# Moving three sets of 128x128 transposes from the matrix engine to block transfers and VectorE in a one-core macaron block

## The chip, the cores and the metric

The kernel runs on one core of one Trainium2 chip. The metric is the device time of one execution in microseconds (us); lower is better. The engines are named as in the profile: PE is TensorE's matrix multiplies, PEld its weight loads, DVE is VectorE, ACT is ScalarE, POOL is GpSimd, SP is SyncE, which only issues transfers here.

## The reference, cut to what matters

The input is x of 2 batches, 512 rows, 256 columns, in float32. Three residual blocks follow one another:

```
x = x + 0.5 * ffn(layernorm(x))
x = x + attention(layernorm(x))
x = x + 0.5 * ffn(layernorm(x))        # same weights as the first
ffn(h)       = fwht(silu(h @ W1.T) * (h @ W3.T)) @ W2.T                 # hidden width 1024
attention(h) : a second layernorm with gamma and beta, then fused = h @ expand.T
               query, key (32 wide), local and value parts (linear * gelu(pre)), causal scores plus a position bias,
               probabilities = softmax(scores); out = concat(local, probabilities @ value) @ project.T
```

## The kernel before, in words

Everything stays on the chip between the blocks. The 512 rows of a batch are four tiles of 128 rows. For float32 accuracy each operand of a product is split into a high and a low half: ACT copies the value into the high half, DVE subtracts to get the low half, and PE multiplies three pairs of halves. So PE work comes in groups of three matmuls, all of them issued on line 1002 (`mm`).

A product needs its moving or stationary operand with the contracted dimension on the partitions, so normalized rows and softmax probabilities must be transposed. Before, PE does that in 128x128 blocks: `transposes` (L1042) for the normalized rows, and L1160 for the probabilities. They land in PSUM, from where ACT and DVE make the two halves (L622 and L845 for rows, L655 and L937 for probabilities).

The order of work is one list of steps, `STEPS`, which PE, ACT and DVE all walk through, each doing its own part of every step. A step is (kind, number, batch, tile). The kinds are:

- `t`: transposes of a tile of normalized rows. Set 0 is for the first FFN, 1 for attention, 2 for the second FFN
- `up`: a chunk of 128 hidden columns of an FFN, 24 matmuls with 512 columns. ACT applies silu to the first half (L571), DVE multiplies with the second (L811, the gate), ACT copies the high half (L578), DVE makes the low half (L817)
- `loc`, `val`: the same for attention's local and value parts, with gelu
- `had`, `down`: the folded W2 and the second product of an FFN; a `down` tile is added to the residual by DVE (L888, L897)
- `qk`, `score`: query and key rows, and the scores. After `qk` ACT writes two half tiles, SP copies them over to the other partitions (L431), ACT and DVE make the rows that PE reads (L583, L854). DVE turns scores into logits (L867), ACT exponentiates all four tiles of a batch (L597)
- `pt`: the transposed probabilities: tile i has i+1 blocks, so ten for each batch
- `vw`: value times projection (L660 and L941 make the halves)
- `out`: an attention output tile: six matmuls for the local part, then 3(i+1) for the probabilities; DVE adds it to the residual in two instructions (L888, L894)

PSUM has eight banks. Chunks use a ring of four. All other steps use `acc`, four banks in the order of the list `ACCS`: a step's first matmul waits (`bank_free`) until the step four places ahead of it in `ACCS` has been read out (`released_by`). For an `out` tile that means both of its residual additions. The ring works alike: a chunk waits for the gate of the chunk two before it.

The last product's high and low halves of a chunk are held back by one step: `pending` is the chunk whose halves are still to be made, and they are made after the next step's own work (`deferred`), or ahead of it.

SP is a queue too. Its transfers are issued in program order and each one's wait blocks all behind it: loads, then the copies of `qk` for both batches, then the outputs of both batches (L436).

Of the kernel before, what the change touches and what calls it, by code (L numbers as in the profile page):

```python
# [31 lines left out]
P = 128  # L32
B, S, D, H = 2, 512, 256, 1024
QK, EXP = D // 8, 2 * D
NT = S // P
# [34 lines left out]
def steps():  # L70

    def first_ffn():
        up, t = [tiles("up", 0, b, NC) for b in range(B)], [tiles("t", n, 1 - n) for n in range(B)]
        had = tiles("had", 0, 0)
        return (tiles("t", 0, 0) + up[0][:6] + t[0][:2] + up[0][6:7] + t[0][2:] + up[0][7:] + up[1][:EARLY - 1]
                + had[:2] + up[1][EARLY - 1:EARLY] + had[2:] + tiles("down", 0, 0) + up[1][EARLY:6] + t[1]
                + up[1][6:])  # L90

    def attention():

        down, out, t = tiles("down", 0, 1), tiles("out", 0, 0), [tiles("t", 2, 0), tiles("t", 1, 1)]
        loc, val, score, pt, vw = ([tiles(kind, 0, b, n) for b in range(B)] for kind, n in
                                   (("loc", KD), ("val", KD), ("score", NT), ("pt", NT), ("vw", NT)))
        return ([("qk", 0, 0, 0)] + down[:2] + score[0][:2] + down[2:3] + score[0][2:] + down[3:]
                + loc[0] + t[1] + val[0] + pt[0][:3] + [("qk", 0, 1, 0)] + loc[1][:1] + pt[0][3:] + vw[0]
                + out[:2] + score[1][:2] + out[2:3] + score[1][2:] + out[3:] + val[1] + pt[1] + loc[1][1:] + t[0][:2]
                + vw[1][:2] + t[0][2:] + vw[1][2:])  # L100

    def second_ffn():
        up, t = [tiles("up", 1, b, NC) for b in range(B)], tiles("t", 2, 1)
        return (up[0][:1] + tiles("out", 0, 1) + up[0][1:5] + t[:2] + up[0][5:6] + t[2:] + up[0][6:] + up[1][:1]
                + tiles("down", 1, 0) + up[1][1:] + tiles("down", 1, 1))

    return first_ffn() + attention() + second_ffn()


# [5 lines left out]

STATISTICS_AFTER = {("out", 0, 0, 0): (), ("out", 0, 0, 1): (), ("out", 0, 0, 2): (),
                    ("score", 0, 1, 1): (("out", 0, 0, 0), ("out", 0, 0, 1)), ("score", 0, 1, 3): (("out", 0, 0, 2),)}
QK_ROWS_AFTER = {("down", 0, 1, 0): 0, ("vw", 0, 0, 1): 1}


# [3 lines left out]
    return following[0] in ("up", "loc", "val", "t", "had", "pt", "vw")  # L124


def numbered(kinds):

    return {s: n for n, s in enumerate(s for s in STEPS if s[0] in kinds)}


GATES = numbered({"up", "loc", "val"})
NORMED = numbered({"t"})
ACCS = numbered({"t", "qk", "had", "down", "score", "pt", "vw", "out"})

SUMS = numbered({"down", "out"})
LAST = STEPS[-1]
# [15 lines left out]
def ring_end(s):  # L153

    return RING[s] + 2
# [44 lines left out]
def build_macaron(nc, x_d, w13_d, w2_d, expand_d, proj_d, const_d, gb_d, pos_d, out_d):  # L200
    with ExitStack() as ctx:
# [25 lines left out]
        WP = sb("proj_split", [P, EXP // P, 2, D], F32R)  # L227
        XT = sb("normed_T", [P, B, 2, KD, S], F32R)
        HID = sb("hidden_T", [P, HIDDEN_SLOTS, 2, S], F32R)
        QKS = sb("qk_rows", [P, 2, S], F32R)  # L230
        gated = sb("gated", [P, GATE_BUFS, S])
        outer = sb("outer_norm", [P, 2, D])
        normed = sb("normed", [P, NT, D])
# [46 lines left out]
        bias_ready, rel_ready, half_ready = sem("bias_ready"), sem("rel_ready"), sem("half_ready")  # L280
        warm_ready, table_ready = sem("warm_ready"), sem("table_ready")
        warm_done = sem("warm_done")
        pos_abs, pos_exp, pos_ln, pos_slope = sem("pos_abs"), sem("pos_exp"), sem("pos_ln"), sem("pos_slope")

        def logits(b, i):
# [39 lines left out]
        def affine_out(s):  # L325

            return acc_bank(s)[:, D:2 * D]

        def filled(s):

            return (ring_full, ring_end(s)) if s in RING else (acc_full, ACCS[s] + 1)

        def hidden(slot, part):
# [64 lines left out]
        @block.sync  # L398
        def _(sp):
            def load_x(b, t):  # L400
                sp.dma_start(X[:, b, t], x_d[b, t * P:(t + 1) * P, :]).then_inc(x_in[b][t], 16)

            def load_w13(c):
                if c >= 4:
                    sp.wait_ge(*w13_split(c - 4))
                sp.dma_start(w13_raw[:, c % 4], w13_d[c]).then_inc(w13_in[c], 16)

            for t in (0, 2):
                load_x(0, t)
# [16 lines left out]
            sp.dma_start(att_raw[:, KD * EXPAND_COLS:KD * EXPAND_COLS + EXP // P * D], proj_d).then_inc(proj_in, 16)  # L426
            for b in range(B):
# [106 lines left out]
        def _(act):  # L534
# [65 lines left out]
            def transposed_high(s):  # L600
# [14 lines left out]
                    src = affine_out(s)  # L615
                else:
                    act.wait_ge(*filled(s))
                    src = acc_bank(s)[:, 0:D]
# [11 lines left out]
            for s in STEPS:  # L630
# [20 lines left out]
                if kind == "pt":  # L651
                    act.wait_ge(*filled(s))
                    if b:
                        act.wait_ge(*filled(("out", 0, 0, i)))
                    nc.scalar.activation(PT[:, 0, 0:i + 1, i * P:(i + 1) * P],  # L655
                                         acc_bank(s)[:, 0:(i + 1) * P].rearrange("p (j q) -> p j q", q=P),
                                         ACT.Copy).then_inc(pt_hi, 1)
# [3 lines left out]
                if pending:  # L661
                    gate_high(pending)
                pending = s if kind in ("up", "loc", "val") else None
# [28 lines left out]
        def _(dve):  # L692
# [58 lines left out]
            def normed_free(s):  # L751

                n = NORMED[s]
                if n >= NT:
                    before = next(r for r in NORMED if NORMED[r] == n - NT)
                    dve.wait_ge(*filled(("t", 0, 0, s[3] | 1) if n < 2 * NT else before))

            def tile_statistics(kind, s):

# [72 lines left out]
            def transposed_low(s):  # L832
                _, f, b, i = s
                n = NORMED[s]
                if f == 1:
                    source = affine_out(s)
                else:
                    source = acc_bank(s)[:, 0:D]
# [64 lines left out]
                normalize("ffn0", 0, ("t", 0, 0, t))  # L903
            split_first_w13(0)

            pending = None
            shifted = set()
            for n, s in enumerate(STEPS):
# [25 lines left out]
                if kind == "pt":  # L934
                    dve.wait_ge(pt_hi, SOFT[s] + 1)
                    high, low = (PT[:, h, 0:i + 1, i * P:(i + 1) * P] for h in range(2))
                    nc.vector.tensor_tensor(low, acc_bank(s)[:, 0:(i + 1) * P].rearrange("p (j q) -> p j q", q=P),  # L937
                                            high.bitcast(F32), ALU.subtract).then_inc(pt_lo, 1)
# [4 lines left out]
                if pending:  # L943
                    gate_low(pending)
                pending = s if kind in ("up", "loc", "val") else None
                if s == ("up", 0, 0, 1):
                    first_statistics(1, range(NT))
                if s == ("up", 0, 0, 3):
# [51 lines left out]
        def _(pe):  # L1000
# [82 lines left out]
            warm_up(WARM_UP)  # L1083
            for s in STEPS:
                kind, f, b, i = s
                bank_free(s)
                if kind == "t" and s[:3] != ("t", 0, 0):
                    transposes(s)
# [139 lines left out]
```

## Time and profile before

| | before |
|---|---|
| median of 3 runs | 199.97 us (199.96 to 200.23) |
| profiled execution, its own time | 199.91 us |
| its span, first to last instruction | 198.2 us |
| granted TensorE clock, mean | 1.00 |
| DVE busy | 132.1 us (67%) |
| ACT busy | 96.2 us (49%) |

The profile is of one execution. An engine's busy time is the time in which one of its instructions ran. The chain that ended last is followed back from the last instruction: at each step to what released it, or to the instruction ahead of it on its engine. In the tables of instructions a line can be that of a helper, so the names of the tiles tell what is done.

### The profile page before, as it was taken

To read this page: it belongs to the slowest core of one execution; us is meant where nothing else is said; L and a number is where in the kernel's file an instruction comes from. 1 tells how busy PE (TensorE), PEld (TensorE's weight loads), DVE (VectorE), ACT (ScalarE), POOL (GpSimd) and SP (SyncE) were. 2 spreads that over 40 slices of the span, in tenths; PEclk is the share of its full clock that TensorE was granted. 3 is DMA by queue.
4 is the path that set the end of the run, shared out by engine and by line. 5 is a ranking of instruction groups with operands and counts; after the bars stand their busy time and mean duration, and the time that the engine had idled before them with its cause. 6 is when DMAs were issued, how large, how long until landed. Compare 5 with 4: busy or idle time off the path is not lost.

```text
span 198.2 us, 2981 instructions
## 1 busy us (share of the span) xinstructions
PE 193.2 (97%) x1033; PEld 163.5 (82%) x1033; DVE 132.1 (67%) x306; ACT 96.2 (49%) x189; POOL 51.5 (26%) x58
## 2 busy tenths in 40 slices
PE   7999999999999999999999999999999999999994
PEld 2698888888888888888899887998888888888894
DVE  3748777987869977688699686683863532355522
ACT  2468454869417762677775577213554101443200
POOL 4269795000469910399100200011000000000000
DMA  5990000062000020000200000000000011000011
GB/s 166 342 340 17 0 0 2 0 246 103 0 0 0 3 53 0 2 2 3 53 0 3 0 2 0 3 0 2 0 0 3 0 53 53 0 3 0 0 53 53
DMA packets 4830, 7.72 MB, mean 39 GB/s; under 512 B 848, under 2 KB 3280, under 8 KB 4560
## 3 DMA queue, kind: packets, MB, share of 16 engines
q1 hardware_dynamic: 4368, 7.15, 10.8%
q10 hardware_dynamic: 448, 0.39, 0.6%
q8 instruction: 8, 0.13, 0.3%
q14 instruction: 6, 0.05, 0.1%
HBM read 5.97 MB, written 1.05 MB: 35 GB/s over the span
## 4 chain that ended last, share of the span: by engine, by line
PE 94%; DVE 3%; DMA 1%; ACT 1%; issue 0%; DVEq 0%
PE ring L1002 55%; PE acc L1002 35%; PE acc L1042 2%; DMA residual<-x_in 1%; PE acc L1160 1%; DVE bn L733 1%; PE acc L1050 1%; DVE gated L811 0%; DVE hidden_T L817 0%; ACT hidden_T L578 0%; DVE mean_var L736 0%; DVE normed_T L841 0%; DVE residual L897 0%; ACT normed_T L620 0%; DVE normed_T L845 0%
## 5 line engine op out<-in xcount | busy, mean ns | idle before, releaser
L1002 PE MATMUL ring<-normed_T,w_split 128*128 128x512 f32 (+1 forms) x408 | 90.2, 379 | 0.3 <-DVE normed_T L841 0.3
L1002 PEld LDWEIGHTS ring<-normed_T,w_split 128*128 128x128 f32 x408 | 72.7, 188 | 14.3 <-issue 0.7
L571 ACT ACTIVATE gated<-ring 128x512 f32<-128x512 f32 x40 | 23.8, 598 | 52.3 <-PE ring L1002 51.8
L1002 PE MATMUL acc<-w_split,hidden_T 128*128 128x512 f32 (+1 forms) x247 | 45.4, 334 | 0.0
L1002 PEld LDWEIGHTS acc<-w_split,hidden_T 128*128 128x128 f32 x247 | 38.4, 189 | 5.6 <-DVE w_split L931 0.4
L811 DVE TENSOR_TENSOR gated<-gated,ring 128x512 f32<-128x512 f32 x34 | 23.4, 687 | 29.4 <-PE ring L1002 29.1
L817 DVE TENSOR_TENSOR hidden_T<-gated,hidden_T 128x512 fp32r<-128x512 f32 x32 | 22.9, 716 | 2.0 <-ACT hidden_T L578 1.7
L578 ACT ACTIVATE hidden_T<-gated 128x512 fp32r<-128x512 f32 x32 | 20.1, 628 | 6.0 <-DVE gated L811 5.5
L1002 PE MATMUL ring<-normed_T,expand_split 128*128 128x512 f32 x96 | 22.9, 392 | 0.0
L1002 PEld LDWEIGHTS ring<-normed_T,expand_split 128*128 128x128 f32 x96 | 17.7, 188 | 3.6
L888 DVE TENSOR_TENSOR residual<-residual,acc 128x256 f32<-128x256 f32 x24 | 10.0, 415 | 15.2 <-PE acc L1002 15.1
L459 POOL TENSOR_TENSOR rstd<-var_eps,minus_half 128x4 f32<-128x4 f32 x5 | 5.3, 1051 | 37.6 <-DVE var_eps L774 37.5
L1002 PE MATMUL acc<-proj_split,hidden_T 128*128 128x256 f32 x96 | 13.5, 286 | 0.0
L1002 PEld LDWEIGHTS acc<-proj_split,hidden_T 128*128 128x128 f32 x96 | 12.3, 190 | 0.3
L475 POOL TENSOR_SCALAR outer_norm<-residual,mean_var,rstd 128x256 f32<-128x256 f32 x8 | 12.1, 1515 | 0.2
L622 ACT ACTIVATE normed_T<-acc 128x256 fp32r<-128x256 f32 x20 | 7.6, 381 | 6.8 <-PE acc L1042 4.7
L845 DVE TENSOR_TENSOR normed_T<-acc,normed_T 128x256 fp32r<-128x256 f32 x20 | 8.4, 420 | 0.3
L1002 PE MATMUL acc<-w_prod_split,probs_T 128*128 128x256 f32 x60 | 8.5, 283 | 0.0
L597 ACT ACTIVATE raw<-raw,soft_stats 128x128 f32<-128x128 f32 (+3 forms) x8 | 4.5, 559 | 7.7 <-DVE soft_stats L867 7.7
L487 POOL TENSOR_TENSOR w_split<-raw,w_split 128x512 fp32r<-128x512 f32 x5 | 6.5, 1293 | 6.6 <-ACT w_split L547 5.3
L897 DVE TENSOR_TENSOR residual<-residual,acc 128x256 f32<-128x256 f32 x16 | 6.7, 420 | 2.1 <-PE acc L1002 1.6
L1002 PEld LDWEIGHTS acc<-w_prod_split,probs_T 128*128 128x128 f32 x60 | 7.8, 192 | 0.0
(91 smaller groups left out, 192.6 us busy)
## 6 DMA issues: line engine op xcount, KB each, us to landing
raw<-w_in SPq DMA_DIRECT2D x7, 256.0 KB, 4.0
w_raw<-expand_in SPq DMA_DIRECT2D x1, 1152.0 KB, 5.1
w_raw<-w_in SPq DMA_DIRECT2D x1, 1024.0 KB, 6.7
out<-residual SPq DMA_DIRECT2D x8, 128.0 KB, 1.7
residual<-x_in SPq DMA_DIRECT2D x6, 128.0 KB, 6.3
w_raw<-proj_in SPq DMA_DIRECT2D x1, 512.0 KB, 6.1
normed<-normed SPq DMA_DIRECT2D x4, 128.0 KB, 2.2
residual<-x_in ACTq DMA_DIRECT2D x2, 128.0 KB, 2.9
```

The costliest lines, as they stand in the source:

```text
L459: nc.gpsimd.tensor_tensor(rstd[:, c], ve[:, c], minus_half[:], ALU.pow).then_inc(rstd_ready, 1)
L475: nc.gpsimd.tensor_scalar(outer[:, t % 2], X[:, b, t], mv[:, c, 0:1], rstd[:, c:c + 1], ALU.subtract, ALU.mult).then_inc(outer_ready, 1)
L487: nc.gpsimd.tensor_tensor(W13[:, c, 1], w13_raw[:, c % 4], W13[:, c, 0].bitcast(F32), ALU.subtract).then_inc(pool_w13_lo, 1)
L571: nc.scalar.activation(gated[:, n % GATE_BUFS], ring_bank(s), ACT.Silu if s[0] == "up" else ACT.Gelu).then_inc(act_ready, 1)
L578: nc.scalar.activation(gate_dst(s, 0), product_tile(s), ACT.Copy).then_inc(gate_hi, 1)
L622: nc.scalar.activation(XT[:, b, 0, :, i * P:(i + 1) * P], src.rearrange("p (k m) -> p k m", k=KD), ACT.Copy).then_inc(xt_hi, 1)
L811: nc.vector.tensor_tensor(product_tile(s), gated[:, n % GATE_BUFS], ring_bank(s, 1), ALU.mult)\
L817: nc.vector.tensor_tensor(gate_dst(s, 1), product_tile(s), gate_dst(s, 0).bitcast(F32), ALU.subtract)\
L845: nc.vector.tensor_tensor(XT[:, b, 1, :, c], source.rearrange("p (k m) -> p k m", k=KD), XT[:, b, 0, :, c].bitcast(F32), ALU.subtract).the ...
L888: nc.vector.tensor_tensor(X[:, b, t], X[:, b, t], half, ALU.add).then_inc(x_half, 1)
L897: nc.vector.tensor_tensor(X[:, b, t], X[:, b, t], acc_bank(s)[:, 0:D], ALU.add).then_inc(x_done, 1)
L1002: return nc.tensor.matmul(out, stationary, moving, start=start, stop=stop)
```

## The change

Twenty-eight PE transposes leave PE: those of the probabilities of both batches (steps `pt`, 10 and 10) and those of the last normalization of batch 1 (steps `t`, set 2, batch 1: 8). For each of the three sets SP issues sixteen transfers. Each moves one 32x32 block position of all 128x128 tiles of the set from block row i, column j to block row j, column i of the buffer `staged` (runs of 32 elements, 128 bytes; 10 tiles for probabilities, 8 for rows). When all sixteen have landed, one DVE instruction transposes the 32x32 blocks of the whole set (`turn`) back into the buffer that they came from. ACT and DVE then make the halves from there and not from PSUM. The steps of a shuffled set keep their places for ACT and DVE; PE skips them, and they have no bank in `ACCS`.

The order changes too. The probabilities of batch 0 now alternate with the `vw` tiles, behind the first `loc` chunk of batch 1. Those of batch 1 move behind the first chunk of the second FFN, with the last two `vw` tiles, and a second chunk stands in front of that batch's `out` tiles. The last normalization of batch 1 moves between `down` tiles, and the first chunk of batch 1 no longer stands ahead of them. `HELD_THROUGH` lists steps over which the halves of a pending chunk are held back further.

```diff
-                + loc[0] + t[1] + val[0] + pt[0][:3] + [("qk", 0, 1, 0)] + loc[1][:1] + pt[0][3:] + vw[0]
-                + out[:2] + score[1][:2] + out[2:3] + score[1][2:] + out[3:] + val[1] + pt[1] + loc[1][1:] + t[0][:2]
-                + vw[1][:2] + t[0][2:] + vw[1][2:])
+                + loc[0] + t[1] + val[0] + [("qk", 0, 1, 0)] + loc[1][:1] + alternate(pt[0], vw[0])
+                + out[:2] + score[1][:2] + out[2:3] + score[1][2:] + out[3:] + val[1] + loc[1][1:] + t[0][:3]
+                + vw[1][:1] + t[0][3:] + vw[1][1:2])
     def second_ffn():
-        up, t = [tiles("up", 1, b, NC) for b in range(B)], tiles("t", 2, 1)
-        return (up[0][:1] + tiles("out", 0, 1) + up[0][1:5] + t[:2] + up[0][5:6] + t[2:] + up[0][6:] + up[1][:1]
-                + tiles("down", 1, 0) + up[1][1:] + tiles("down", 1, 1))
+        up, t, down = [tiles("up", 1, b, NC) for b in range(B)], tiles("t", 2, 1), tiles("down", 1, 0)
+        return (up[0][:1] + tiles("vw", 0, 1)[2:] + tiles("pt", 0, 1) + up[0][1:2] + tiles("out", 0, 1) + up[0][2:]
+                + down[:2] + t + down[2:] + up[1] + tiles("down", 1, 1))
...
+TURNED_AFTER = {("qk", 0, 1, 0): ("pt", 0, 0), ("up", 1, 0, 0): ("pt", 0, 1), ("down", 1, 0, 0): ("t", 2, 1)}
+HELD_THROUGH = alternate(tiles("pt", 0, 0), tiles("vw", 0, 0, NT - 1)) + tiles("t", 2, 0, NT - 1) + tiles("vw", 0, 1, 1)
+SHUFFLED = [("pt", 0, 0), ("pt", 0, 1), ("t", 2, 1)]
...
+            def shuffle(group):
+                n, tiles_in = SHUFFLED.index(group), shuffle_tiles(group)
+                if group[0] == "pt":
+                    sp.wait_ge(exp_ready, SOFT[(*group, NT - 1)] + 1)
+                else:
+                    sp.wait_ge(normed_ready, NORMED[(*group, NT - 1)] + 1)
+                if n:
+                    sp.wait_ge(turned, n)
+                for i in range(BLOCKS):
+                    for j in range(BLOCKS):
+                        r, c = slice(i * BLOCK, (i + 1) * BLOCK), slice(j * BLOCK, (j + 1) * BLOCK)
+                        sp.dma_start(staged[c, 0:tiles_in.shape[1], r], tiles_in[r, :, c])\
+                            .then_inc(blocks_moved[n], 16)
             for b in range(B):
+                if b and ("pt", 0, 0) in SHUFFLED:
+                    shuffle(("pt", 0, 0))
                 for which in range(2):
                     ...
+            for group in SHUFFLED[1:]:
+                shuffle(group)
...
+            def turn(group):
+                n, tiles_out = SHUFFLED.index(group), shuffle_tiles(group)
+                dve.wait_ge(blocks_moved[n], 16 * BLOCKS * BLOCKS)
+                nc.vector.transpose(tiles_out.rearrange("p m q -> p (m q)"),
+                                    staged[:, 0:tiles_out.shape[1]].rearrange("p m q -> p (m q)")).then_inc(turned, 1)
...
+                if s in TURNED_AFTER:
+                    turn(TURNED_AFTER[s])
...
-                if s == ("up", 1, 0, 3):
+                if s == ("up", 1, 0, 2):
                     ffn_normalize(1, 1)
```

## Rows read from the trace of the kernel before

**Rows 1.** The profile's page: busy time of each engine.

```profile
PE 193.2 (97%) x1033; PEld 163.5 (82%) x1033; DVE 132.1 (67%) x306; ACT 96.2 (49%) x189; POOL 51.5 (26%) x58
```

**Rows 2.** The chain that ended last: start us, us, what.

```profile
92.69 0.65 PE acc L1160 x6
93.34 1.38 PE acc L1002 x6
94.72 2.73 PE ring L1002 x12
97.45 0.44 PE acc L1160 x4
97.89 10.13 PE acc L1002 x82
...
113.49 1.09 PE acc L1160 x10
114.58 2.79 PE ring L1002 x12
...
118.85 0.69 DVE hidden_T L817
...
119.93 0.44 PE acc L1042 x2
120.37 1.59 PE acc L1002 x12
121.95 2.75 PE ring L1002 x12
124.70 6.47 PE acc L1002 x54
...
142.08 0.44 PE acc L1042 x4
...
184.20 11.32 PE acc L1002 x72
```

**Rows 3.** The timeline from 76 to 109 us, ACT: end of each batch's exponentials.

```profile
80.99 0.19 ACT L597 ACTIVATION_READ_ACCUMULATOR raw<-raw,soft_stats 128x1 f32 x1
...
108.47 0.19 ACT L597 ACTIVATION_READ_ACCUMULATOR raw<-raw,soft_stats 128x1 f32 x1
```

**Rows 4.** The same timeline, 97 to 104 us: DVE from the gate on, and PE's third output tile.

```profile
97.56 0.69 DVE L811 TENSOR_TENSOR gated<-gated,ring 128x512 f32<-128x512 f32 x1 [1.53 <-PE ring L1002]
...
98.56 0.69 DVE L937 TENSOR_TENSOR probs_T<-acc,probs_T 128x512 fp32r<-128x512 f32 x1 [0.31 <-ACT probs_T L655]
...
99.17 0.68 DVE L817 TENSOR_TENSOR hidden_T<-gated,hidden_T 128x512 fp32r<-128x512 f32 x1
...
99.76 0.75 DVE L941 TENSOR_TENSOR w_prod_split<-acc,w_prod_split 128x256 fp32r<-128x256 f32 x2
100.43 1.41 DVE L854 SCALAR_TENSOR_TENSOR qk_rows<-qk_rows,const,normed 128x512 fp32r<-128x512 f32 x2
...
102.87 0.48 DVE L894 SCALAR_TENSOR_TENSOR residual<-acc,soft_stats,residual 128x256 f32<-128x256 f32 x1
...
103.41 0.98 PE L1002 MATMUL acc<-proj_split,hidden_T 128*128 128x256 f32 x6
```

**Rows 5.** Groups by line and shape: busy us, mean ns.

```profile
L867 DVE CUSTOM_DVE_ANT_0 raw<-acc,position_bias 128x512 f32<-128x512 f32 x2 | 1.4, 686 | 0.0
...
L867 DVE CUSTOM_DVE_ANT_0 raw<-acc,position_bias 128x256 f32<-128x256 f32 x2 | 0.8, 420 | 0.0
```

**Rows 6.** Transfers: the page's part 6, and L431's durations of one issue in ns (min, median, max).

```profile
normed<-normed SPq DMA_DIRECT2D x4, 128.0 KB, 2.2
```

```profile
L431 SPq DMA_DIRECT2D normed<-normed x4: 462/491/514, 69.9 to 96.0; - x4
```

**Rows 7.** Queue of the transfers, 11 to 12 us: packets, MB, share of 16 engines.

```profile
q1 hardware_dynamic: 592, 0.35, 113.5%
```

**Rows 8.** The same, 71 to 72 us.

```profile
q1 hardware_dynamic: 120, 0.21, 92.4%
```

More of the change, by code:

```diff
@@ L124, in deferred, with shuffled @@
     return following[0] in ("up", "loc", "val", "t", "had", "pt", "vw")
+HELD_THROUGH = alternate(tiles("pt", 0, 0), tiles("vw", 0, 0, NT - 1)) + tiles("t", 2, 0, NT - 1) + tiles("vw", 0, 1, 1)
 def numbered(kinds):
     return {s: n for n, s in enumerate(s for s in STEPS if s[0] in kinds)}
+SHUFFLED = [("pt", 0, 0), ("pt", 0, 1), ("t", 2, 1)]
+BLOCK = 32
+BLOCKS = P // BLOCK
+def shuffled(s):
+    return s[:3] in SHUFFLED
 GATES = numbered({"up", "loc", "val"})
 NORMED = numbered({"t"})
-ACCS = numbered({"t", "qk", "had", "down", "score", "pt", "vw", "out"})
+ACCS = {s: n for n, s in enumerate(s for s in STEPS if s not in GATES and not shuffled(s))}
 SUMS = numbered({"down", "out"})
@@ L229, in build_macaron @@
         HID = sb("hidden_T", [P, HIDDEN_SLOTS, 2, S], F32R)
+        with nc.sbuf_tensor("staged_blocks", [P, sum(range(1, NT + 1)), P], F32) as staged:
+            pass
         QKS = sb("qk_rows", [P, 2, S], F32R)
+        sb("staged_rest", [P, sum(range(1, NT + 1)) * P - 2 * S])
         gated = sb("gated", [P, GATE_BUFS, S])
@@ L282, in build_macaron @@
         warm_done = sem("warm_done")
+        blocks_moved = [sem(f"blocks_moved{n}") for n in range(len(SHUFFLED))]
+        turned = sem("turned")
         pos_abs, pos_exp, pos_ln, pos_slope = sem("pos_abs"), sem("pos_exp"), sem("pos_ln"), sem("pos_slope")
@@ L327, in affine_out, with shuffle_tiles, transposed_probs @@
             return acc_bank(s)[:, D:2 * D]
+        def shuffle_tiles(group):
+            if group[0] == "pt":
+                m = P * sum(range(1, NT + 1))
+                return raw[:, group[2] * m:(group[2] + 1) * m].rearrange("p (m q) -> p m q", q=P)
+            return normed[:, :, :].rearrange("p t (k q) -> p (t k) q", q=P)
+        def transposed_probs(s):
+            source = logits(*s[2:]) if shuffled(s) else acc_bank(s)[:, 0:(s[3] + 1) * P]
+            return source.rearrange("p (j q) -> p j q", q=P)
         def filled(s):
+            if shuffled(s):
+                return turned, SHUFFLED.index(s[:3]) + 1
             return (ring_full, ring_end(s)) if s in RING else (acc_full, ACCS[s] + 1)
@@ L426, in _ @@
             sp.dma_start(att_raw[:, KD * EXPAND_COLS:KD * EXPAND_COLS + EXP // P * D], proj_d).then_inc(proj_in, 16)
+            def shuffle(group):
+                n, tiles_in = SHUFFLED.index(group), shuffle_tiles(group)
+                if group[0] == "pt":
+                    sp.wait_ge(exp_ready, SOFT[(*group, NT - 1)] + 1)
[8 more added lines that the diff above has]
+                            .then_inc(blocks_moved[n], 16)
             for b in range(B):
+                if b and ("pt", 0, 0) in SHUFFLED:
+                    shuffle(("pt", 0, 0))
                 for which in range(2):
@@ L617, in transposed_high @@
                     act.wait_ge(*filled(s))
-                    src = acc_bank(s)[:, 0:D]
+                    src = normed[:, i] if shuffled(s) else acc_bank(s)[:, 0:D]
                 if s[:3] == ("t", 0, 0):
@@ L655, in _ @@
                     nc.scalar.activation(PT[:, 0, 0:i + 1, i * P:(i + 1) * P],
-                                         acc_bank(s)[:, 0:(i + 1) * P].rearrange("p (j q) -> p j q", q=P),
+                                         transposed_probs(s),
                                          ACT.Copy).then_inc(pt_hi, 1)
@@ L660, in _ @@
                     nc.scalar.activation(VW[:, b, i, 0], acc_bank(s)[:, 0:D], ACT.Copy).then_inc(vw_hi, 1)
-                if pending:
+                if pending and s not in HELD_THROUGH:
                     gate_high(pending)
-                pending = s if kind in ("up", "loc", "val") else None
+                    pending = None
+                if kind in ("up", "loc", "val"):
+                    pending = s
                 if (kind, f, b) == ("up", 0, 0) and i + 4 < NC:
@@ L755, in normed_free @@
                     before = next(r for r in NORMED if NORMED[r] == n - NT)
-                    dve.wait_ge(*filled(("t", 0, 0, s[3] | 1) if n < 2 * NT else before))
+                    if shuffled(before):
+                        dve.wait_ge(xt_lo, n - NT + 1)
+                    else:
+                        dve.wait_ge(*filled(("t", 0, 0, s[3] | 1) if n < 2 * NT else before))
             def tile_statistics(kind, s):
@@ L837, in transposed_low @@
                 else:
-                    source = acc_bank(s)[:, 0:D]
+                    source = normed[:, i] if shuffled(s) else acc_bank(s)[:, 0:D]
                 dve.wait_ge(xt_hi, n + 1)
@@ L936, in _ @@
                     high, low = (PT[:, h, 0:i + 1, i * P:(i + 1) * P] for h in range(2))
-                    nc.vector.tensor_tensor(low, acc_bank(s)[:, 0:(i + 1) * P].rearrange("p (j q) -> p j q", q=P),
+                    nc.vector.tensor_tensor(low, transposed_probs(s),
                                             high.bitcast(F32), ALU.subtract).then_inc(pt_lo, 1)
@@ L942, in _ @@
                                             ALU.subtract).then_inc(vw_lo, 1)
-                if pending:
+                if pending and s not in HELD_THROUGH:
                     gate_low(pending)
-                pending = s if kind in ("up", "loc", "val") else None
+                    pending = None
+                if kind in ("up", "loc", "val"):
+                    pending = s
                 if s == ("up", 0, 0, 1):
@@ L1085, in _ @@
                 kind, f, b, i = s
+                if shuffled(s):
+                    continue
                 bank_free(s)
```

## The prediction

> **What bounds the kernel now.** I read the page first, then the chain in order of time, then the timeline around the steps that move. The page shows PE busy for 97% of the span, DVE for 67%, ACT for 49% [rows 1]. The chain is PE nearly throughout: what is taken from PE comes off the end, as long as PE never waits for what replaces it. The chain prices a transpose where it counts, on the path: six in 0.65 us, ten in 1.09, so 0.109 each (a transpose's own duration is longer, but they overlap). A chunk costs 2.73 us, a `vw` tile about 0.73 (six matmuls of 0.121 to 0.13) [rows 2].
>
> Two places are not PE's alone. From 97.56 to 103.35 us DVE works with one gap of 0.31: gate, probabilities of tile 3, low half of the chunk, four `vw` low halves, two query/key rows, two additions of `out` tile 0. They end at 102.87 + 0.48 = 103.35, and PE's first matmul of `out` tile 2, whose bank that addition frees, starts at 103.41 [rows 4]. PE comes there just as DVE is done. The second place is behind 117.37, where the chain leaves PE for DVE; between the end of the chunk (117.37) and the next (121.95) lie 4.58 us, and the eight transposes (0.87) and 24 matmuls (2.90) in it account for 3.77. So 0.81 is waiting [rows 2].
>
> **The removal.** 28 transposes of 0.109 are 3.05 us: 1.09, 1.09 and 0.87 for the three sets [rows 2]. That would be all, if nothing waited.
>
> **The transfers.** Sixteen issues on SP for each set. The trace has no transfer with runs of 128 bytes, so the price is bounded. An issue of the nearest transfer, SBUF to SBUF, takes 0.46 to 0.51 us and lands 2.2 us after its start [rows 6]; sixteen at 0.5 land 15 x 0.5 + 2.2 = 9.7 us after the first starts. That is the lower end, since a longer list of runs can only add. A set of probabilities has 16 x 32 x 10 = 5120 runs, 320 for each of 16 DMA engines. From 11 to 12 us 592 packets of 600 bytes on average took 1.135 x 16 = 18.2 us of the engines, 31 ns each [rows 7]; at that, 320 take 9.8 us, about 12 with the landing. The copies of 2 KB runs between SBUF partitions cost 0.924 x 16 / 120 = 123 ns a packet [rows 8]; that is the upper end, 39 us. I take the issue's pace, because the small-packet row is the nearer one and gives nearly the same: 10 to 12 us. By the page "DMA: Bandwidth & Descriptors", section Bandwidth, of the Trainium skill, the smallest packets cost about 10.5 ns each; as an estimate from that page a set would need 3.4 us of data movement, and the issues alone would set its time, which leaves the sum as it is. This trace shows only 31 ns for larger packets.
>
> When must they land? Batch 0's exponentials end at 81.18 [rows 3]. DVE comes to `turn` after the low half of the last `val` chunk, near 94.8, but has no work that PE needs until the gate of the `loc` chunk. That chunk now ends at 97.45 - 0.65 = 96.80, since six transposes ahead of it are gone, and its gate starts 0.11 later, at 96.91 [rows 2, 4]. `turn` has no row. Its nearest is an instruction of DVE over 512 columns, 686 ns, against 420 over 256 [rows 5], so 1.04 ns a column and 0.15 fixed: 1.48 us for 1280 columns, 1.2 for 1024. It could be twice that if four-byte blocks go at half pace, never less than nothing. At 1.5 it must start by 95.4, 14.2 us after the exponentials. The 10 to 12 us fit, so transfers and `turn` cost nothing, with 2 to 4 us to spare. At double length `turn` would cost 0.6. Behind the sixteen issues on SP stand the query/key copies of batch 1; they are issued near 94.8 and 95.4, long after the last block transfer has gone out near 89, and land by 97.6, a good microsecond before ACT reads them.
>
> **Stretch one, where the first gain is taken back.** Before, DVE made the low halves of probability tiles 0 to 2 ahead of its busy stretch. Now they stand inside it, alternating with `vw`. Start to start, 512 columns cost 0.61 us on DVE (98.56 to 99.17) and two `vw` tiles 0.67 (99.76 to 100.43), so 0.335 for 256 [rows 4]; by that slope tiles 0, 1, 2 cost 0.20, 0.335, 0.47, together 1.0. DVE's stretch starts at 96.91, has 5.79 - 0.31 = 5.48 of the old work and 1.0 of new: it can't end before 103.39. In alternation each low half also waits for ACT's copy of the same tile, and ACT for PE's `vw` tile. Walked (the first `vw` tile leaves PE at 97.5, its ACT copy ends at 98.0, DVE is free at 97.75; then 0.1 at the second and 0.3 at the query/key rows) I add 0.65: 104.05. PE would be at `out` tile 2 by 103.41 - 1.09 = 102.3 and starts at 104.1. So the set's 1.09 is not gained, and 0.7 is lost besides. The bounds are 0.0 (no added waits) and 0.7.
>
> **Stretch two.** From `out` tile 2 on PE does the old work without batch 1's ten transposes. Its last attention chunk ends at 117.37 + 0.69 - 1.09 = 116.97. There the low half of the last `val` chunk, which the old order had DVE make during the transposes, now comes behind the gate of that `loc` chunk: 0.11 + 0.7 + 0.6, ready near 118.4. The three transposes and the first half of `vw` tile 0 reach 117.95, so PE waits 0.4, does the rest of the tile, one transpose and `vw` tile 1 until 119.8, and waits 0.3 for the last low half of the rows. The second FFN's first chunk starts near 120.1, with two `vw` tiles (1.45) to come: 121.55 against 121.95 before. The waits of 0.81 are replaced by waits of about as much, and net PE is 0.4 ahead. The bounds: none of them stay (1.2 ahead), or they are doubled (0.4 behind).
>
> Then the second set. Its exponentials end at 108.66 + 0.7 = 109.4 [rows 3], DVE reaches `turn` behind the first chunk's gate near 123.5, 14.1 us later, and the two `vw` tiles and the second chunk (4.2 us of PE) stand between it and the first `out` tile, which PE reaches near 127.0, and its probabilities at 127.7. With 1.5 for `turn`, three low halves of 0.34, 0.34 and 0.2 and one of 0.6 for the chunk, they are ready at 126.5. Nothing waits.
>
> **Stretch three.** The last set has from about 138.3 (batch 1 normalized) to 152.7 (`down` tile 0 done) and two more `down` tiles of slack; its copies, `turn` and halves are off the path, and 0.87 is gained. Without the extra chunk between the eighth chunk and `down`, PE runs into that chunk's halves. They need 0.1 + 0.7 + 0.65 + 0.7 = 2.15 us and `down` tile 0 reaches the eighth product after 7/8 of 2.8, 2.45. The same sequence stands before 184.20 without a wait [rows 2]. I allow 0.1.
>
> **The sum.** 0.4 ahead after stretch two (2.18 of transposes, 0.8 of old waits, less 1.8 and 0.7 of new ones), 0.87 in stretch three, less 0.1: 1.2 us off the profiled execution's 199.91, its 198.2 of span and 1.7 around it. That is 198.7; the median before is 0.06 above the profiled time, which changes nothing. By the terms' bounds: with stretch one at 0.0, 1.9 off; with stretch two's waits gone as well, 2.7 off, 197.2; with `turn` at double length and doubled waits, 0.2 slower.
>
> **Rivals.**
>
> A. The forecast, DVE takes back the first set's gain: 198.7, own range 197.9 to 199.4. For it speaks how exactly DVE and PE meet at 103.35 [rows 4]. Chance 0.47.
>
> B. PE waits hardly anywhere: 2.0 to 2.8 off, 197.1 to 197.9. It needs ACT and DVE to alternate without waits, and more than my DVE sum of 103.39 allows it can't give. Chance 0.19.
>
> C. The transfers land late, and the kernel is slower. The mechanism: SP's issue grows with the number of runs, or the engines need over 38 ns for a run (12.2 us for 320), so that the first set takes more than 14.2 us. Then DVE stands at `turn`, with the gates and halves behind it, and PE waits for `out`, microsecond for microsecond; the second set costs the same beyond a further 1.2. It decides from 15.4 us a set: 1.2 lost, which is the whole gain. At 16.5 us, 1.0 for each issue or 45 ns a run, 2.3 + 1.1 - 1.2 gives 202.1. For it: nothing in the trace has 320 runs in an issue. Against it: 31 ns in a row with packets five times as long [rows 7]. Chance 0.22, a good half of it below 202.
>
> D. Losses and gains cancel, within 0.4 of 199.97: the doubled `turn` with stretch two's waits at their bound. Chance 0.09.
>
> E. Rearranging copies are many times slower than plain ones. If each 128-byte run cost what a 2 KB one does, 123 ns [rows 8], a set would take 39 + 2 us: 27 late in the first, 26 in the second, and the third would miss its slack by over 20: near 270. "DMA: Bandwidth & Descriptors", section Rules for kernel authors, of the Trainium skill warns of just this: a plain transfer with a rearranged access pattern is 19 times slower than the hardware's transpose. At a nineteenth of the rate of the copies here a set would take over 100 us. The runs here are 32 contiguous elements, and no row of this trace shows such a slowdown. Chance 0.03.
>
> **How the numbers follow.** About 0.2% (0.4 us) is what a measurement of this kernel tells from no change. A and B are faster by more; so is a small part of C. Faster 0.68, same 0.09, slower 0.23. The range of 197.1 to 201.3 reaches down to B's end and up into C, and leaves 0.18 out, nearly all above.
>
> **What would show each step.** In the changed kernel's profile: SP's sixteen block transfers some 8 us from first to last issue, all landed before 93; `turn` at 1.5 us. No DVE wait for a transfer, else C. PE's first matmul of `out` tile 2 at 104 and the wait ahead of it charged to DVE's residual addition; at 102.4 it would be B. The second FFN's first chunk near 120.1. PE waits in the batch 1 `out` tiles would be the second set late. `down` tile 0 without a wait of over 0.2. I would be wrong above all by the price of a transfer with 320 runs, which no row gives, and by DVE's order in stretch one, where each 0.1 counts in full.

## The result, and the profile after

The changed kernel takes 199.15 us (median of 6, 199.04 to 199.59) against 199.97 before: ratio 0.9956, 95% interval 0.9943 to 0.9968. On a second chip (run 11 below) it was 199.23 against 200.05, 0.9966 (0.9952 to 0.9980). Forecast were 198.7, within 197.1 to 201.3, and faster. The gain is 0.8 us, where 3.05 us of transposes left PE.

The profiled execution took 199.04 us with a span of 197.3, against 199.91 and 198.2. Its busy times, and its chain in order of time from the end of batch 0's last value chunk (lines of the helpers have moved: L1002 is L1072 now, L1042 is L1112, L888/L894 are L947/L953):

```profile
PE 190.1 (96%) x1005; PEld 160.7 (81%) x1005; DVE 135.8 (69%) x309; ACT 95.9 (49%) x189; POOL 51.5 (26%) x58
```

```profile
92.83 1.36 PE acc L1072 x6
94.19 2.72 PE ring L1072 x12
96.91 1.45 PE acc L1072 x12
...
99.38 1.41 DVE qk_rows L913 x2
...
102.53 0.60 DVE hidden_T L876
103.13 0.34 DVE residual L947
...
103.50 0.50 DVE residual L953
...
104.04 4.62 PE acc L1072 x35
108.65 8.24 PE ring L1072 x36
...
117.68 0.61 DVE hidden_T L876
...
118.33 0.63 PE acc L1072 x3
...
120.31 2.97 PE ring L1072 x12
123.28 1.43 PE acc L1072 x12
124.71 2.75 PE ring L1072 x12
127.46 6.47 PE acc L1072 x54
...
183.30 11.32 PE acc L1072 x72
```

Against [rows 2] one sees where the chain now leaves PE: from about 98.4 to 104.0 it runs over ACT and DVE, and again around 118 and 120. The timeline of the same profile, at DVE's first transpose and gate and at PE's waits, with the idle time and its releaser in brackets. The line at 117.29 is a group of PE that did not wait:

```profile
95.29 1.50 DVE L969 STREAM_TRANSPOSE raw<-staged_blocks 128x1280 f32<-128x1280 f32 x1
...
97.02 0.69 DVE L870 TENSOR_TENSOR gated<-gated,ring 128x512 f32<-128x512 f32 x1 [0.22 <-PE ring L1072]
...
104.04 0.98 PE L1072 MATMUL acc<-proj_split,hidden_T 128*128 128x256 f32 x6 [1.06 <-DVE residual L953]
...
117.29 0.61 PE L1072 MATMUL acc<-proj_split,hidden_T 128*128 128x256 f32 x3
...
118.33 0.62 PE L1072 MATMUL acc<-proj_split,hidden_T 128*128 128x256 f32 x3 [0.43 <-DVE hidden_T L876]
...
120.31 2.97 PE L1072 MATMUL ring<-normed_T,w_split 128*128 128x512 f32 x12 [0.33 <-DVE normed_T L904]
```

And the block transfers: what one issue on SP takes (ns, min, median, max), the time from the start of an issue to its landing over all 48, the same for the last transfer of the first set alone, whose issue starts at 91.47, and the transfers' queue while the third set moves, 139 to 150 us.

```profile
L474 SPq DMA_DIRECT2D staged_blocks<-raw x32: 614/615/1129, 81.4 to 119.8; - x32
L474 SPq DMA_DIRECT2D staged_blocks<-normed x16: 585/611/613, 139.1 to 148.9; - x16
...
DMA to landing us min/median/max: 1.9/1.9/3.3
```

```profile
staged_blocks<-raw SPq DMA_DIRECT2D x1, 40.0 KB, 3.3
```

```profile
q1 hardware_dynamic: 4080, 0.49, 27.6%
```

**A yardstick.** Up to 93 us PE does the same work in the same order in all kernels here, but that point moves by up to 0.8 us from one execution to the next (the value chunk ends at 92.69 before, 92.83 after, 93.47 in run 7). A part of it is the landing of the first load (3.28 before, 3.58 in run 7); the rest builds up behind it. So beside the timed ratio I use one stretch of each chain: from the end of batch 0's last value chunk to the start of the last four `down` tiles. Before it is 184.20 - 92.69 = 91.51 us [rows 2]; after, 183.30 - 92.83 = 90.47. Each of these values is of one profiled execution; the one kernel that was profiled twice, the changed one, gave 90.47 and 90.48 (run 11).

| run | time, us | ratio to before (95% interval) | stretch, us | gain in it |
|---|---|---|---|---|
| changed | 199.15 | 0.9956 (0.9943 to 0.9968) | 90.47 | 1.04 |
| 1 without the first set | 198.82 | 0.9934 (0.9921 to 0.9946) | 90.06 | 1.45 |
| 2 third set only | 199.13 | 0.9949 (0.9937 to 0.9962) | 90.60 | 0.91 |
| 3 halves held | 199.21 | 0.9950 (0.9937 to 0.9964) | 90.46 | 1.05 |
| 4 value halves early | 198.44 | 0.9916 (0.9902 to 0.9929) | 89.79 | 1.72 |
| 5 held, normalization later | 198.58 | 0.9928 (0.9915 to 0.9942) | 89.84 | 1.67 |
| 6 as 4, a tile in front of the chunk | 198.01 | 0.9903 (0.9890 to 0.9917) | 89.32 | 2.19 |
| 7 moves of 5 and 6 | 197.40 | 0.9877 (0.9861 to 0.9892) | 88.71 | 2.80 |
| 8 transfers of set 1 split | 207.85 | 1.0395 (1.0376 to 1.0414) | | |
| 9 without the second set | 199.85 | 0.9993 (0.9984 to 1.0003) | 91.09 | 0.42 |
| 10 as 6, without the first set | 197.94 | 0.9895 (0.9882 to 0.9909) | 88.88 | 2.63 |
| 11 changed, again | 199.23 | 0.9966 (0.9952 to 0.9980) | 90.48 | 1.03 |
| 12 as 10, normalization later | 197.76 | 0.9880 (0.9864 to 0.9896) | 88.80 | 2.71 |

### The profile page after: what moved, and what is told of

Same layout as the page of the kernel before. It is cut to its first block, busy times and chain, and to the rows that moved or that the text cites. A ratio compares the mean times of both kernels' runs of the same rounds, so it can differ in the third digit from the quotient of the medians.

```text
span 197.3 us, 2966 instructions
## 1 busy us (share of the span) xinstructions
PE 190.1 (96%) x1005; PEld 160.7 (81%) x1005; DVE 135.8 (69%) x309; ACT 95.9 (49%) x189; POOL 51.5 (26%) x58
## 3 DMA queue, kind: packets, MB, share of 16 engines
HBM read 5.97 MB, written 1.05 MB: 36 GB/s over the span
## 4 chain that ended last, share of the span: by engine, by line
PE 91%; DVE 5%; DMA 1%; ACT 1%; issue 1%; DVEq 0%
PE ring L1072 56%; PE acc L1072 33%; DMA residual<-x_in 1%; PE acc L1112 1%; DVE qk_rows L913 1%; DVE bn L789 1%; DVE hidden_T L876 1%; DVE w_prod_split L1007 1%; PE acc L1120 1%; ACT w_prod_split L714 0%; DVE probs_T L1003 0%; DVE gated L870 0%; ACT qk_rows L637 0%; DVE residual L953 0%; DVE mean_var L792 0%
## 5 line engine op out<-in xcount | busy, mean ns | idle before, releaser
L1072 PE MATMUL ring<-normed_T,w_split 128*128 128x512 f32 (+1 forms) x408 | 89.9, 378 | 0.6 <-DVE normed_T L904 0.3
L1072 PEld LDWEIGHTS ring<-normed_T,w_split 128*128 128x128 f32 x408 | 72.8, 188 | 14.8 <-issue 1.2
L1072 PE MATMUL acc<-w_split,hidden_T 128*128 128x512 f32 (+1 forms) x247 | 45.3, 333 | 0.0
L1072 PEld LDWEIGHTS acc<-w_split,hidden_T 128*128 128x128 f32 x247 | 38.4, 189 | 5.6 <-DVE w_split L997 0.4
L1072 PE MATMUL ring<-normed_T,expand_split 128*128 128x512 f32 x96 | 22.6, 391 | 0.0
L1072 PEld LDWEIGHTS ring<-normed_T,expand_split 128*128 128x128 f32 x96 | 17.8, 188 | 3.7
L947 DVE TENSOR_TENSOR residual<-residual,acc 128x256 f32<-128x256 f32 x24 | 9.9, 412 | 12.8 <-PE acc L1072 12.7
L1072 PE MATMUL acc<-proj_split,hidden_T 128*128 128x256 f32 x96 | 13.8, 286 | 1.5 <-DVE residual L953 1.1
L1072 PEld LDWEIGHTS acc<-proj_split,hidden_T 128*128 128x128 f32 x96 | 12.6, 191 | 2.3 <-DVE residual L953 1.3
L1072 PE MATMUL acc<-w_prod_split,probs_T 128*128 128x256 f32 x60 | 8.5, 283 | 0.0
L676 ACT ACTIVATE normed_T<-acc 128x256 fp32r<-128x256 f32 x16 | 5.9, 382 | 4.1 <-PE acc L1112 2.0
L1072 PEld LDWEIGHTS acc<-w_prod_split,probs_T 128*128 128x128 f32 x60 | 7.8, 192 | 0.0
L575 POOL TENSOR_SCALAR position_bias<-position_bias,pos 128x512 f32<-128x512 f32 x1 | 2.4, 2394 | 19.7 <-DVE pos L858 19.7
```

Source lines behind the costliest of these rows:

```text
L676: nc.scalar.activation(XT[:, b, 0, :, i * P:(i + 1) * P], src.rearrange("p (k m) -> p k m", k=KD), ACT.Copy).then_inc(xt_hi, 1)
L947: nc.vector.tensor_tensor(X[:, b, t], X[:, b, t], half, ALU.add).then_inc(x_half, 1)
L1072: return nc.tensor.matmul(out, stationary, moving, start=start, stop=stop)
```

## The experiments

**Run 1, the first set back on PE.**

```diff
-SHUFFLED = [("pt", 0, 0), ("pt", 0, 1), ("t", 2, 1)]
+SHUFFLED = [("pt", 0, 1), ("t", 2, 1)]
-... val[0] + [("qk", 0, 1, 0)] + loc[1][:1] + alternate(pt[0], vw[0])
+... val[0] + pt[0][:3] + [("qk", 0, 1, 0)] + loc[1][:1] + pt[0][3:] + vw[0]
```

The old order around this set comes back with it, and its entries in `TURNED_AFTER` and `HELD_THROUGH` go. So the run prices the set together with the order that it needs.

> The changed kernel with the first set undone: PE transposes batch 0's probabilities again, in the old order of steps there; the sets for batch 1 stay as changed. Theory (VectorE's busy stretch took back more than the first set's ten transposes give): PE has 1.09 us more work, but its third output tile starts where it did before, near 103.5 us and not at 104.0, so the kernel is 0.5 us faster than with all three sets: 198.65 us. Rival (each set gives PE its transposes' time, and what is missing of 3.05 us is lost elsewhere): 1.09 us slower than with all three, 200.2 us.

198.82 us. PE does 1.09 us more and the kernel is 0.4 us faster than the changed one (0.9934 against 0.9956, 90.06 against 90.47 in the stretch). The rival is refuted. The chain of this run has PE through again from 93 to 116 us:

```profile
98.01 10.11 PE acc L1073 x82
108.12 8.30 PE ring L1073 x36
```

**Run 2, only the third set moved.**

```diff
-SHUFFLED = [("pt", 0, 0), ("pt", 0, 1), ("t", 2, 1)]
+SHUFFLED = [("t", 2, 1)]
```

Both `pt` sets and the order of steps around them are as before.

> Only the third set (the last normalization of batch 1) is moved to transfers and VectorE, with the step order of the change behind batch 1's output tiles; both probability sets stay on PE in the old order. Theory: the third set is the one that is gained in full, 8 x 0.109 = 0.87 us, so 199.1 us, the same as all three sets together. Rival (the gain is spread over the sets, some 0.3 us each): 199.7 us.

199.13 us, and 0.91 us in the stretch for 0.87 expected. The third set alone gives about what all three give together.

**Run 9, the second set back on PE.**

```diff
-SHUFFLED = [("pt", 0, 0), ("pt", 0, 1), ("t", 2, 1)]
+SHUFFLED = [("pt", 0, 0), ("t", 2, 1)]
```

`pt[1]` stands behind `val[1]` again, and that batch's `out` tiles behind one chunk of the second FFN.

> The changed kernel with the second set undone: PE transposes batch 1's probabilities, in the old order there; the first and the third set stay as changed. Theory (the second set's 1.09 us are won up to the end of the last local chunk, and a good 0.4 us of them go on later waits and PE's restarts): 0.6 us slower than with all three sets, 199.75 us. Rival (the waits at that place are the same in both orders, so the set gives all that it removes): 1.09 us slower, 200.2 us.

199.85 us; beside run 11 on the same chip 0.62 slower, the same in the stretch (91.09 - 90.47). The rival, 1.09 us slower, is refuted. So of the changed kernel's 1.04 us in the stretch the third set gives 0.9, the second 0.6, and the first takes 0.4.

**Run 3, the halves of batch 1's first local chunk behind two output tiles.** Everything that DVE does ahead of the addition of `out` tile 0 is as changed, but for one low half of 0.6 us.

```diff
-HELD_THROUGH = alternate(tiles("pt", 0, 0), tiles("vw", 0, 0, NT - 1)) + ...
+HELD_THROUGH = alternate(tiles("pt", 0, 0), tiles("vw", 0, 0)) + tiles("out", 0, 0, 2) + ...
-                if pending and not deferred(s):                                # twice: ACT and DVE
+                if pending and not deferred(s) and s not in HELD_THROUGH:
```

> The changed kernel with one thing taken out of VectorE's busy stretch: the high and low halves of batch 1's first local chunk are made behind the additions of output tiles 0 and 1 and no longer ahead of them. Theory (VectorE's work ahead of the addition of output tile 0 sets PE's third output tile): that tile starts 0.6 us earlier, near 103.4 us, and the kernel takes 198.55 us. Rival (ScalarE's copies or PE's own tiles set it, or the 0.6 us is only moved into the scores and comes back by the exponentials): 199.15 us, no change.

199.21 us, nothing won, and the theory's place was still right. Everything in this execution is 0.52 us later than in the changed one (its value chunk ends at 93.35), so `out` tile 2 at 103.95 is 103.43: 0.6 earlier. The timeline shows where it went:

```profile
103.95 0.98 PE L1072 MATMUL acc<-proj_split,hidden_T 128*128 128x256 f32 x6 [0.46 <-DVE residual L953]
...
112.33 1.38 DVE L804 TENSOR_SCALAR normed<-residual,mean_var,rstd 128x256 f32<-128x256 f32 x4 [1.15 <-POOL rstd L513]
113.62 1.28 DVE L870 TENSOR_TENSOR gated<-gated,ring 128x512 f32<-128x512 f32 x2
114.36 3.03 PE L1072 MATMUL ring<-normed_T,expand_split 128*128 128x512 f32 x12 [0.33 <-DVE gated L870]
```

The low half still has to be made, so DVE reaches the gate of the first value chunk at the same time as before the move, and PE now waits there for a ring bank (0.33). DVE waits 1.15 us for GpSimd's roots right ahead of that gate, which needs none of them.

**Run 5, run 3 with that normalization behind the gate.**

```diff
                 if s == ("out", 0, 0, NT - 1):
                     variances("ffn1", 0)
+                if s == ("val", 0, 1, 0):
                     ffn_normalize(1, 0)
```

> The run with the held chunk halves (PE's third output tile 0.6 us earlier, nothing won) and one move more: VectorE normalizes batch 0 behind the gate of batch 1's first value chunk, not ahead of it. Theory (VectorE is the bound from 97 to 114 us, not only up to the addition of output tile 0; the 0.6 us came back because that gate stood behind the 1.15 us in which VectorE waits for GpSimd's roots): the gate comes 1 us or more earlier, PE doesn't wait ahead of the last local chunk, and 0.6 us is gained over the changed kernel: 198.6 us. Rival (what was given back comes from somewhere else in that stretch, the exponentials or the query/key rows): no gain, 199.15 us.

198.58 us, 0.6 under the changed kernel, as expected. The gate now stands inside DVE's wait:

```profile
111.53 0.69 DVE L870 TENSOR_TENSOR gated<-gated,ring 128x512 f32<-128x512 f32 x1 [0.52 <-ACT gated L625]
112.16 1.38 DVE L804 TENSOR_SCALAR normed<-residual,mean_var,rstd 128x256 f32<-128x256 f32 x4
```

**Run 4, the last value chunk's halves ahead of the next gate.**

```diff
-                if pending and not deferred(s):                                # twice: ACT and DVE
+                if pending and (not deferred(s) or s == ("loc", 0, 1, 1)):
```

> The changed kernel with one thing moved at the second place: the halves of batch 1's last value chunk are made ahead of the gate of the next chunk, as the old order did, and not behind it. Theory (that low half comes late for the first value-times-projection tile, and each stop of PE costs a further 0.2 us when it starts again): the wait of 0.43 us at 118.33 and its restart go, the wait ahead of the next chunk shrinks, 0.4 to 0.7 us in all: 198.4 to 198.75 us. Rival (the wait moves on to the rows' last low half, which the same engine makes at the same time as now): 199.1 us.

198.44 us; 0.68 less in the stretch. The wait at 118.33 is gone and one wait, of 0.21, is left in front of the chunk. Of the chain, and of the timeline:

```profile
119.75 3.00 PE ring L1072 x12
122.75 1.43 PE acc L1072 x12
```

```profile
119.75 3.00 PE L1072 MATMUL ring<-normed_T,w_split 128*128 128x512 f32 x12 [0.21 <-DVE normed_T L904]
```

**Run 6, a tile in front of the chunk besides.**

```diff
-                + vw[1][:1] + t[0][3:] + vw[1][1:2])
+                + vw[1][:1] + t[0][3:] + vw[1][1:3])
...
-        return (up[0][:1] + tiles("vw", 0, 1)[2:] + ...
+        return (up[0][:1] + tiles("vw", 0, 1)[3:] + ...
```

> The run with the early value halves (198.44 us) and the third value-times-projection tile of batch 1 in front of the second FFN's first chunk. Theory (what is left at that place is a wait of 0.3 us ahead of the chunk and 0.25 us that a stopped PE needs more for the work it starts again with): the tile's 0.73 us cover the wait, and both go, 0.5 us less than in that run: 197.95 us. Rival (a restart costs nothing, the longer first chunk is how the profile draws it): 0.3 us less, 198.15 us. Second rival (ScalarE then makes the rows' high half later, and the wait stays): no difference, 198.45 us.

198.01 us, and 0.47 less in the stretch than run 4. In the chain the same twelve matmuls now take 2.75 where they took 3.00 behind a wait, and in the timeline they overlap with the group ahead of them:

```profile
118.50 0.29 PE acc L1112 x2
118.78 1.58 PE acc L1072 x12
120.37 2.75 PE ring L1072 x12
123.12 0.71 PE acc L1072 x6
```

```profile
118.68 1.69 PE L1072 MATMUL acc<-proj_split,hidden_T 128*128 128x256 f32 x12
120.21 2.91 PE L1072 MATMUL ring<-normed_T,w_split 128*128 128x512 f32 x12
```

From their own start to their end the twelve take 2.91 us without a wait and 3.00 behind one. So they are hardly slower behind a stop. What a stop costs beyond its idle time is mostly the overlap: without one, the chunk starts at 120.21 while the group ahead ends at 118.68 + 1.69 = 120.37. An idle time in the profile starts at the end of the last matmul and leaves that out. The wait was 0.21 and 0.47 was won. The times alone (0.9916 and 0.9903, overlapping intervals) would not tell the rivals apart; the chain does.

**Run 7, all four moves.**

> All four moves on the changed kernel: held local halves, later normalization, early value halves, value-times-projection tile in front of the chunk. If the places are independent the gains add: 0.6 + 0.7 + 0.5 under 199.15, 197.35 us. If VectorE's work in the whole stretch from 97 to 120 us is the bound, the first 0.6 us is lost again behind it and it is 197.95 us, as without the first two moves.

197.40 us: the gains add (0.63 from run 5, 1.15 from run 6, 1.76 together in the stretch). This is 1.2% under the kernel before, 0.8% under the changed one by the two ratios.

**Run 8, the same bytes in twice as many transfers.**

```diff
-                        sp.dma_start(staged[c, 0:tiles_in.shape[1], r], tiles_in[r, :, c])\
-                            .then_inc(blocks_moved[n], 16)
+                        m = tiles_in.shape[1]
+                        for part in ((slice(0, m // 2), slice(m // 2, m)) if n == 0 else (slice(0, m),)):
+                            sp.dma_start(staged[c, part, r], tiles_in[r, part, c]).then_inc(blocks_moved[n], 16)
```

> The changed kernel with each of the first set's sixteen transfers split in two by tiles: 32 transfers of 160 runs for each engine's ten, the same bytes. Theory (an issue has a fixed price of about 0.5 us, since 64 runs took 0.51 and 320 take 0.61): 32 issues take 17 to 18 us, the set lands near 100.5 us, VectorE stands at its transpose for some 5 us, and PE loses that less nothing: 203.5 to 204.5 us. Rival (an issue costs by its runs): 32 issues take as long as 16 did, 10.7 us, and the time stays 199.15 us.

207.85 us. An issue takes 0.60 us with 160 runs as with 320, so it is the issue that is paid, and the 32 take 21.7 us. The rival is refuted; the theory had the price right in kind and too low. Below are SP's issues and their durations, who waits from 90 to 130 us (total, times, longest), the chain at `out` tile 2, and the engines from 105 to 110 us, where the third figure from the right is the granted clock:

```profile
81.94 21.67 SPq L476 DMA_DIRECT2D staged_blocks<-raw  x32
```

```profile
L476 SPq DMA_DIRECT2D staged_blocks<-raw x48: 602/604/1478, 81.9 to 128.0; - x48
```

```profile
DVE raw L970 <- DMA staged_blocks<-raw: 8.9, 1, 8.9
...
PE acc L1073 <- DVE w_prod_split L1008: 7.2, 1, 7.2
```

```profile
112.86 4.62 PE acc L1073 x35
```

```profile
105.00:110.00 5.00, 2.45 (x11) 2.45 (x12) 4.96 (x9) 3.58 (x11) 0.00 (x0) 0.50 0.21 49
```

DVE stands 8.9 us at the transpose, PE 7.2 us behind it; then the granted clock is 0.50, the lower of its two levels (1.2 of 2.4 GHz), after PE had stood. `out` tile 2 starts at 112.86, 8.8 us later than in the changed kernel: a wait at the transpose passes on microsecond for microsecond, as rival C had it. Rival C is real: it is this, with the landing too late.

**Runs 10, 12 and 11: is the first set worth having once DVE is unloaded?** Run 10 is run 6 with the first set back on PE, run 12 adds the later normalization.

> The run with early value halves and the tile in front of the chunk (198.01 us), with the first set back on PE in the old order. Theory (the first set, with VectorE's order as changed, costs 0.45 us more than it gives, whatever stands behind it): 197.55 us. Rival (with the later waits gone, PE has nothing to hide its own ten transposes behind, and they show): 198.0 us or more.

> The run without the first set, with early value halves and the tile in front of the chunk (197.94 us), and batch 0's normalization moved behind the first value gate as in the fastest run so far (197.40 us, with all three sets). Theory (without the first set VectorE is not late at that gate, so the move is worth nothing, and the first set's ten transposes are worth having only once VectorE's stretch is unloaded): 197.9 us, 0.5 us behind the version with all three sets. Rival (the fastest run owes its time to that move, not to the first set): 197.4 us.

> The changed kernel as it is, on the chip of the other runs of this call: 199.15 us, 0.996 of the kernel before; the yardstick for the differences of the single sets.

Run 10 took 197.94 us. In the stretch it is 0.44 under run 6 (88.88 against 89.32), the 0.45 expected; the timed ratios (0.9895 and 0.9903) are too near each other to show it. Run 12 took 197.76, ratio 0.9880, against 0.9877 of run 7, which has all three sets. That expectation failed: the first set is not worth 0.5 us even in the unloaded order, but 0.1 in the stretch (88.80 against 88.71, one execution of each), which the timing can't tell from nothing. Run 11 repeats the changed kernel's time.

## Why the prediction was right, and which term was off

**The place of the loss** was right. `out` tile 2 was forecast to start at 104.1 us and starts at 104.04, after a wait of 1.06 on DVE's second residual addition; `turn` was put at 1.48 and 1.2 us and takes 1.50 and 1.24. Run 1 confirms it: that set, with its order of steps, costs more than it gives. What failed there is a sentence behind it, that each 0.1 in DVE's order counts in full. Run 3 took 0.6 out and got nothing, since DVE is the bound until the gate at 113 us, not only up to 103.4.

**Stretch two** is the mis-sized term. Forecast was PE 0.4 us ahead at the batch 1 `out` tiles. Measured from the value chunk's end, and with the chunk that moved in front (2.75) taken off, they start 127.46 - 92.83 - 2.75 = 31.88 us behind it, against 124.70 - 92.69 = 32.01 before [rows 2]: 0.13 ahead. Both waits are there at the forecast length (0.43 for 0.4, 0.33 for 0.3). What the prediction left out is the overlap that PE loses at each stop. Counted along the chain, from end to end, the three matmuls behind the first wait take 0.63 where 0.36 is usual, the chunk behind the second 2.97 where 2.75 is usual, together 0.5. The matmuls themselves are not slower: the three take 0.61 from start to end at 117.29, without a wait, and 0.62 behind one. The sum set unlike things against each other: its 0.8 for the old order was taken from end to end and had this loss in it, its 0.7 for the new one was idle time alone. The new waits with their lost overlap are 0.43 + 0.33 + 0.5 = 1.3, which is 0.5 more than before. Some of it was made up ahead: up to the end of the last local chunk PE was 0.61 ahead and not 0.4 (116.90 - 92.83 against 117.37 - 92.69). Runs 4 and 6 gave back waits and lost overlap together, 1.15.

**Stretch three** was forecast at 0.77 (0.87 less 0.1) and is 0.91: from the start of the `out` tiles to the last `down` tiles, 183.30 - 127.46 + 2.75 = 58.59 against 59.50 [rows 2]. There is no wait at `down` tile 0; the 0.1 was needless. Run 2 shows 0.91 by itself.

**The sum**: 0.13 + 0.91 = 1.04 in the stretch, less 0.14 by which the value chunk ended later in this execution, which leaves 0.9 of the 1.2 forecast; 199.04 against 198.7.

**The transfers** fit, as forecast, but with a far smaller margin. An issue takes 0.61 us, not 0.5, and the next starts 0.65 after its start. The sixteenth starts at 91.47, and in this execution it lands 3.3 us after that and not the usual 1.9: the set lands at 94.7, 13.4 us after its first issue where 10 to 12 were forecast, and DVE comes for it at 95.29. That is a margin of 0.55 us, not 2 to 4, and the forecast sign "all landed before 93" failed. The late last landing is not steady. In the profile of run 11, the same kernel, the last transfer takes 1.9 us and the set lands 2.0 us ahead of DVE; runs 3 and 7 have the late one again (3.2 and 3.5 us). What delays it is open. The runs of 128 bytes cost 0.276 x 16 x 11 / 4080 = 12 ns each of one DMA engine's time, under the 31 ns of [rows 7].

The page "DMA: Bandwidth & Descriptors", section Bandwidth, of the Trainium skill has about 10.5 ns for each of 64 packets of a 4 KB load from HBM issued by GpSimd. That is the time of a whole load over its packets, on another path, so its nearness to the 12 ns here confirms nothing. Section Rules for kernel authors of the same page of the Trainium skill, from which rival E was drawn, sets a plain transfer with a rearranged pattern against the hardware's transpose; no run here uses the latter, so its factor of 19 was not measured. The price that rival E feared, 123 ns a run, did not come: it is 12, and run 8 shows that the issues set the pace. E's "over 100 us" doesn't follow from [rows 8] either: a nineteenth of 0.21 MB in a microsecond would move the 0.66 MB of a set in some 60 us.

**The rivals.** B asked for 2.0 to 2.8 us off and no waits; runs 6, 7, 10 and 12 reach that (2.2 to 2.8 in the stretch) in other orders, so PE's time was there to be had. C was 0.55 us of margin away from its first wait in the profiled execution.

## What to carry to other kernels

Taking work from the busiest engine is worth its time only where the engine that gets the work has room at that moment; look at each place by itself (here +0.9, +0.6 and -0.4 us for three sets of the same kind), and not at the mean busy share, 67% of DVE here. When a wait is removed and nothing is won, look for the next instruction of the same in-order engine that the late one waits for, and for waits in its queue that stand ahead of work which needs none of them. A wait of PE costs more than the idle time that the profile gives, since the overlap with the matmuls ahead is lost too; set waits against each other by one measure, from end to end. To compare orders that differ by tenths of a microsecond, measure a stretch of the chain between two fixed points beside the whole time.

## What the runs showed of the hardware

- A transfer issued by SP between SBUF partitions in 32x32 blocks costs 0.60 to 0.61 us of SP whether it has 160, 256 or 320 runs. The plain copies with 64 runs of 2 KB took 0.49 before [rows 6].
- DVE transposes 32x32 blocks of four-byte elements at the rate of its other instructions: 1.50 us for 1280 columns, 1.24 for 1024.
- Of the block transfers of the first set the last one usually lands 1.9 us after the start of its issue, but 3.2 to 3.5 us after it in three of the eight profiled executions of kernels that issue this set in sixteen transfers.
- A short wait costs PE 0.2 to 0.27 us beyond the idle time shown. It is mostly lost overlap with the matmuls ahead: three matmuls take 0.61 us from start to end without a wait and 0.62 behind one, twelve take 2.91 and 2.97 to 3.00.
- After PE had stood for 7.2 us its granted clock showed 0.50 between 105 and 110 us.
